# Removal stage of a four-layer graph kernel: codes of far row blocks as a bias from counts, own columns of ten graphs by VectorE, far codes ahead of the flag's wait

## The diff under test

Three things change in the removal stage.

- Codes: in blocks 0 to 3 TensorE no longer multiplies the row blocks beyond the next one with the table of ones; what they add to the code is the same for all columns, so it is the count of the row beyond, which TensorE sums with one-column matmuls (`row_counts_beyond`), VectorE turns into a bias, and ScalarE adds as it reads the codes out, now one graph at a time instead of four.
- Own columns: for the last 4, 3, 2 and 1 graphs of blocks 0, 1, 2 and 3 VectorE multiplies the bits in place with one instruction; `current` skips these graphs on TensorE and ScalarE.
- `far_codes` of the first three graphs of a block is issued by TensorE ahead of its wait for the flag instead of behind it.

```diff
@@ -490,6 +490,8 @@
     B, N, NB = z.B, z.N, z.NB
     R, SLOW, RING, TF = FAST_ROUNDS, P, 3, 5
     T8 = K["T8"]
+    SPLIT = 4
+    by_vector = [4, 3, 2, 1] + [0] * (NB - 4)
     first, second, third = range(0, 3), range(3, 6), range(6, 8)
 
     def own_pieces(nb):
@@ -509,6 +511,8 @@
         dist = [s.sb(f"dist{i}", [P, N], F16) for i in range(TF)]
         w = s.sb("w", [P, 19, B], F32)
         y16 = s.sb("y16", [P, B], F16)
+        beyond = [s.sb(f"beyond{i}", [P, B], F32) for i in range(2)]
+        bias_ready, own_ready = s.sem("bias_ready"), s.sem("own_ready")
         row = norm_buffers(s.sb, s.sem, "n", NB)
         first_h = s.sem("first_h")
         ev, sp_ = s.sb("ev", [P, B], BF16), s.sb("sparse", [P, B], BF16)
@@ -534,6 +538,15 @@
         def column(name, nb, b):
             return K[name][:, b * NB + nb:b * NB + nb + 1]
 
+        def current_number(nb, b):
+            return sum(B - k for k in by_vector[:nb]) + b + 1
+
+        def own_number(nb, b):
+            return sum(by_vector[:nb]) + b - (B - by_vector[nb]) + 1
+
+        def beyond_counts(nb):
+            return pl[:, 16 + nb, :]
+
         def wide(nb):
             return 2 * P if nb < NB - 1 else P
 
@@ -570,7 +583,7 @@
                     n0 = nb * P
                     for e in range(4):
                         b = 4 * c + e
-                        blocks = list(range(nb + 1, NB)) + [nb]
+                        blocks = (list(range(nb + 1, NB)) if nb >= SPLIT else [nb + 1]) + [nb]
                         for mb in blocks:
                             k = P if mb == nb else wide(nb)
                             u0 = N - P if mb == nb else N - 2 * P if mb == nb + 1 else 0
@@ -583,9 +596,14 @@
                 def row_counts(nb):
 
                     for b in range(B):
-                        for mb in range(nb, NB):
-                            mm = add(pl[:, nb, b:b + 1], T8[:, b, mb, nb * P:(nb + 1) * P], K["ones8"][:, 0:1])
-                    return mm
+                        for mb in range(nb, NB if nb >= SPLIT else nb + 2):
+                            add(pl[:, nb, b:b + 1], T8[:, b, mb, nb * P:(nb + 1) * P], K["ones8"][:, 0:1])
+
+                def row_counts_beyond(nb):
+
+                    for b in range(B):
+                        for mb in range(nb + 2, NB):
+                            add(beyond_counts(nb)[:, b:b + 1], T8[:, b, mb, nb * P:(nb + 1) * P], K["ones8"][:, 0:1])
 
                 def near_counts(nb):
                     for b in range(B):
@@ -608,6 +626,8 @@
                 def current(nb, graphs):
 
                     for b in graphs:
+                        if b >= B - by_vector[nb]:
+                            continue
                         pe.wait_ge(far_stay, nb * B + b + 1)
                         n0 = nb * P
                         o = take()
@@ -618,7 +638,10 @@
 
                 def far_counts(nb, graphs):
                     for b in graphs:
-                        pe.wait_ge(cur_ready, nb * B + b + 1)
+                        if b >= B - by_vector[nb]:
+                            pe.wait_ge(own_ready, own_number(nb, b))
+                        else:
+                            pe.wait_ge(cur_ready, current_number(nb, b))
                         for jb in range(nb + 2, NB):
                             add(pl[:, jb, b:b + 1], T8[:, b, nb, jb * P:(jb + 1) * P], K["ones8"][:, 0:1])
 
@@ -640,7 +663,10 @@
                     mm.then_inc(done, 1)
 
                 pe.wait_ge(pl_clear, 1)
-                row_counts(0).then_inc(pl_summed, 1)
+                row_counts_beyond(0)
+                row_counts(0)
+                row_counts_beyond(1)
+                pe.drain().then_inc(pl_summed, 1)
                 for c in range(B // 4):
                     codes(0, c)
                 for nb in range(NB):
@@ -653,6 +679,8 @@
                             if more:
                                 near_counts(nb)
                                 row_counts(nb + 1)
+                            if nb + 2 < SPLIT:
+                                row_counts_beyond(nb + 2)
                             if nb > 0:
                                 far_codes(prev, second)
                                 current(prev, first)
@@ -675,13 +703,12 @@
                         far_counts(prev, third)
                     if more:
                         pe.drain().then_inc(pl_summed, 1)
+                        far_codes(nb, first)
                     pe.wait_ge(flag_ready, nb + 1)
                     go = pe.value_load(flag_bits, min_val=0, max_val=FLAG_MAX)
                     with pe.If(go > 0):
                         with pe.Fori(0, SLOW) as k:
                             lost(nb, spans, spar, shit, k + 1, slost)
-                    if more:
-                        far_codes(nb, first)
 
             @block.scalar
             def _(act):
@@ -695,9 +722,18 @@
                     return ring[q % RING]
 
                 def codes(nb, c):
+                    if nb < SPLIT:
+                        act.wait_ge(bias_ready, nb + 1)
                     o = take()
-                    a.activation(cand[nb % 2][:, 4 * c:4 * c + 4, 0:wide(nb)], o[:].rearrange("p (e k) -> p e k", e=4)[:, :, 0:wide(nb)],
-                                 ACT.Identity, bias=minus4096[:, 0:1]).then_inc(cand_ready, 1)
+                    if nb < SPLIT:
+                        for e in range(4):
+                            b = 4 * c + e
+                            last = a.activation(cand[nb % 2][:, b, 0:wide(nb)], o[:, e * 2 * P:e * 2 * P + wide(nb)],
+                                                ACT.Identity, bias=beyond[nb % 2][:, b:b + 1])
+                        last.then_inc(cand_ready, 1)
+                    else:
+                        a.activation(cand[nb % 2][:, 4 * c:4 * c + 4, 0:wide(nb)], o[:].rearrange("p (e k) -> p e k", e=4)[:, :, 0:wide(nb)],
+                                     ACT.Identity, bias=minus4096[:, 0:1]).then_inc(cand_ready, 1)
                     act.drain().then_inc(ring_free, 1)
 
                 def distances(nb, graphs):
@@ -808,7 +846,10 @@
                     dve.drain()
                     v.tensor_tensor(shift[nb % 2][:], near, u, ALU.add)
                     v.tensor_tensor(of_block("kb", nb), b2, a1, ALU.subtract)
-                    v.tensor_copy(s1, pk[:, 1, :])
+                    if nb + 1 < SPLIT:
+                        v.scalar_tensor_tensor(s1, pk[:, 1, :], 4096.0, beyond[(nb + 1) % 2][:], ALU.subtract, ALU.subtract)
+                    else:
+                        v.tensor_copy(s1, pk[:, 1, :])
                     dve.drain()
 
                 def candidates(nb, h):
@@ -828,7 +869,12 @@
                         if nb < NB - 1:
                             if nb > 0:
                                 dve.wait_ge(stay_stored[b], 16 * nb)
-                                dve.wait_ge(cur_ready, n - B + 1)
+                                if b < B - by_vector[nb - 1]:
+                                    dve.wait_ge(cur_ready, current_number(nb - 1, b))
+                            if b >= B - by_vector[nb]:
+                                rest = T8[:, b, nb, n0:N]
+                                v.scalar_tensor_tensor(rest, d[:, 0:N - n0], column("kd", nb, b), rest, ALU.not_equal, ALU.mult,
+                                                       saturate=False).then_inc(own_ready, 1)
                             v.tensor_scalar(stays[:, b, 0:N - n0], d[:, 0:N - n0], column("kd", nb, b), None,
                                             ALU.not_equal, saturate=False).then_inc(far_stay, 1)
                         else:
@@ -836,6 +882,8 @@
                             v.scalar_tensor_tensor(diag, d[:, 0:P], column("kd", nb, b), diag, ALU.not_equal, ALU.mult, saturate=False)\
                                 .then_inc(far_stay, 1)
 
+                dve.wait_ge(pl_summed, 1)
+                v.tensor_scalar(beyond[0][:], beyond_counts(0), -4096.0, None, ALU.add).then_inc(bias_ready, 1)
                 norm_mean(nc, dve, K["X"][:, 0:NB, :], row)
                 norm_scale(nc, dve, row, 0)
                 for h in range(2):
@@ -847,7 +895,9 @@
                     if nb > 0:
                         v.tensor_tensor(base, pl[:, nb, :], s1, ALU.subtract)
                     else:
-                        v.tensor_copy(base, pl[:, 0, :])
+                        v.scalar_tensor_tensor(base, pl[:, 0, :], 4096.0, beyond[0][:], ALU.add, ALU.add)
+                    if nb + 1 < SPLIT:
+                        v.tensor_scalar(beyond[(nb + 1) % 2][:], beyond_counts(nb + 1), -4096.0, None, ALU.add).then_inc(bias_ready, 1)
                     dve.drain()
                     limits(nb)
                     for k in range(R):
```

## What the kernel has to compute

```python
def step(carry, n):
    row = jnp.take(carry, n, axis=0)
    nbi = row.astype(jnp.int32)
    num = jnp.sum(nbi)
    sf = jnp.where(num > T_DIL, (num + K_DIL - 1) // K_DIL, 1)     # 10, 2
    rank = jnp.cumsum(nbi)
    rm = row & (rank % sf == 0)
    rm = jnp.where((mask_b[n] != 0) & (num > 1), rm, False)
    keep = ~rm
    carry = carry.at[n].set(row & keep)
    carry = carry.at[:, n].set(carry[:, n] & keep)
    return (carry, None)
```

## Where the time went without the edit

| | |
|---|---|
| measured, median of 3 runs | 1330.38 us (1329.29 to 1331.5) |
| the profiled execution's own time | 1330.83 us |
| its span | 1329.1 us |
| granted TensorE clock, mean | 0.96 |
| busy: TensorE, VectorE, ScalarE | 91%, 60%, 45% |
| end of the fixed rounds of the first and the last block | 178.6 and 350.8 us |
| ScalarE reading codes of four graphs, 1024 elements a row | 1114 ns |
| ScalarE on 128 elements a row | 401 ns |

### Profiler output for the unedited kernel

How to read it: one execution, slowest core, us unless ns; L and a number is a source line. 1 busy time by engine, 2 the same in 40 slices (tenths; PEclk the granted TensorE clock), 3 DMA queues, 4 the chain that set the end, 5 groups by cost and what they waited for, 6 DMA issues and landing times. The chain is left out here.

```text
span 1329.1 us, 29132 instructions
## 1 busy us (share of the span) xinstructions
PE 1204.1 (91%) x10849; PEld 1033.7 (78%) x10849; DVE 791.4 (60%) x2835; ACT 595.4 (45%) x1519; POOL 114.8 (9%) x129
## 2 busy tenths in 40 slices
PE   4999799988598999998989999899998899998998
PEld 4999666655377787777869999799998599996554
DVE  5999455566655655565542544444536466676983
ACT  4888246766644454454322333404343432332441
POOL 4432000000000000000000000023323010110000
PEclk9999889987599999999989999999999899999999
DMA  9977011111235665446324756036757335462931
GB/s 323 314 262 278 2 23 27 28 19 22 73 155 222 229 248 200 183 191 244 126 89 174 301 219 274 1 120 246 282 211 285 127 127 207 186 241 84 407 96 48
DMA packets 105523, 229.06 MB, mean 172 GB/s; under 512 B 34529, under 2 KB 53153, under 8 KB 105377
## 3 DMA queue, kind: packets, MB, share of 16 engines
q1 hardware_dynamic: 104656, 227.07, 46.3%
q10 hardware_dynamic: 720, 0.07, 0.0%
HBM read 185.70 MB, written 37.75 MB: 168 GB/s over the span
## 5 line engine op out<-in xcount | busy, mean ns | idle before, releaser
L1371 PE MATMUL lay_acc<-lay_z,k_otheradj 128*128 128x128 f32 x1024 | 118.3, 277 | 0.0
L1371 PEld LDWEIGHTS lay_acc<-lay_z,k_otheradj 128*128 128x128 f32 x1024 | 117.1, 194 | 0.0
L1371 PE MATMUL lay_acc<-lay_z,k_keepadj 128*128 128x128 f32 x1024 | 117.0, 275 | 0.0
L1371 PEld LDWEIGHTS lay_acc<-lay_z,k_keepadj 128*128 128x128 f32 x1024 | 115.6, 192 | 0.0
L1419 ACT ACTIVATE lay_junk<-lay_o 128x128 bf16<-128x128 f32 x128 | 37.7, 295 | 124.2 <-DVEq L1508 123.9
L1102 ACT ACTIVATE fuse_dist<-fuse_prank,k_kb 128x512 f16<-128x512 f32 (+2 forms) x96 | 55.2, 575 | 76.1 <-PE fuse_prank L993 72.9
L1485 DVE TENSOR_TENSOR lay_o<-lay_ring,k_vec 128x512 f32<-128x512 f32 x32 | 22.1, 692 | 106.2 <-PE lay_ring L1364 106.2
L1465 POOL TENSOR_TENSOR lay_bl<-k_vec,k_mask 128x256 f32<-128x256 f32 x32 | 21.2, 664 | 617.9 <-DVEq L1498 614.2
L993 PE MATMUL fuse_prank<-k_fore,k_T 128*128 128x128 fp8e5 (+3 forms) x416 | 63.3, 291 | 10.5 <-PEq L140 7.2
L333 PE MATMUL att_acc<-att_rhs,att_adjT 128*128 128x130 f32 x512 | 59.8, 280 | 13.9 <-POOLq L285 12.3
L333 PEld LDWEIGHTS att_acc<-att_rhs,att_adjT 128*128 128x128 f32 x512 | 59.1, 195 | 14.4 <-POOLq L285 12.4
(11 more groups left out here) (288 smaller groups left out, 2722.4 us busy)
## 6 DMA issues: line engine op xcount, KB each, us to landing
k_keepadj<-in_adj_cols SPq DMA_DIRECT2D x28, 1024.0 KB, 9.1
k_keepadj<-keptT SPq DMA_DIRECT2D x12, 2048.0 KB, 10.8
k_otheradj<-keptT SPq DMA_DIRECT2D x12, 2048.0 KB, 11.5
att_adjT<-in_adj_cols SPq DMA_DIRECT2D x16, 1024.0 KB, 8.2
k_otheradj<-in_adj_cols SPq DMA_DIRECT2D x16, 1024.0 KB, 10.5
keptT<-k_keepadj SPq DMA_DIRECT2D x16, 1024.0 KB, 4.6
keptT<-k_otheradj SPq DMA_DIRECT2D x16, 1024.0 KB, 4.3
lay_rowf<-in_adj_rows SPq DMA_DIRECT2D x32, 512.0 KB, 14.6
```

The source lines that it names most:

```text
L1371: mm = t.matmul(acc[i % 2][k][:, ib % HB, :], adjT[i % 2][:, jb, ib * P:(ib + 1) * P], zz[i % 2][:, jb, :], start=(jb == 0), stop=(jb == N ...
```

## Measured

The edit saved 1.3% of the run time.

The changed kernel takes 1313.16 us (median of 4 runs, 1311.1 to 1315.19) against 1330.14 us for the kernel before in the same comparison: ratio 0.9871, 95% interval 0.985 to 0.9893, 17.0 us faster. The forecast was 1311 us with a range of 1299 to 1322, and faster.

The account below looks back on a forecast made before the run. TensorE bounds the removal stage from 200 to 270 us, rounds between VectorE and TensorE from 305 us on. Code, identity-matmul and flag-wait savings total 29 us of TensorE's path; with a third lost, 19 us remain: 1311 us, range 1299 to 1322.

Parts of the forecast that it names:

- What bounds the stage: Removal stage: TensorE binds between 200 and 270 us; from 305 us on, rounds between VectorE and TensorE bind.
- The codes: Blocks 1 to 3: 96 code matmuls removed at 0.13 us, 12.3 us; block 0: 48 removed, 8.2 us, some 3 taken back.
- 5 off the start: Block 0: 48 of 56 code matmuls go, 8.2 us; earlier counts and the wait for the bias take back some 3.
- common reduction by a third: Whole stage: a third of the 29 us gain on TensorE's path is let be lost, leaving 19 us.
- way to the other side: Removal stage: VectorE multiplies, split ScalarE codes and TensorE's 0.68 clock in blocks 2 and 3 give 1335 us; slower 0.04.
- The own columns: Ten graphs by VectorE: TensorE is spared 7.6 us; multiplies cost VectorE 1.0 to 1.4 us each, 10 to 14 us.
- The flag's wait: TensorE idles about 1 us in each of seven blocks, now covered by far codes; 4 us counted.
- The rival: Removal rounds: multiplies add 14 us, split codes delay candidates 6 us, TensorE's clock falls to 0.68; slower 0.04.
- 6 us for the split ScalarE codes: Removal stage: ScalarE codes, read out split, delay the candidates by 6 us.
- end at 1335 us: Whole kernel: finishing time if multiplies, delayed candidates and the 0.68 clock in blocks 2 and 3 all strike; slower 0.04.

## Review

### Why the prediction was right, and which of its terms were not

**The main cause.** TensorE bounds blocks 0 to 3 of the removal stage, and each of the three parts takes work or a wait from its path there. This was read from kernels with all eight combinations of the three parts: the bias from counts, the own columns by VectorE, the early far codes. A block is timed from the end of the fixed rounds of the block before to the end of its own, and block 0 from the first count matmul. By medians the bias is worth most: it takes 7.1, 7.1, 12.2 and 10.8 us off, put alone, on the early far codes, on the own columns and on both; 9.3 in the mean. The early far codes take 3.8, 3.8, 6.6 and 5.2 off (mean 4.9), the own columns 0.3, 3.0, 5.4 and 6.8 (mean 3.9). That is 18.1 together for 17.0 measured; the kernels were timed in three comparisons, in which the kernel before took 1330.14, 1330.88 and 1330.99 us. In the traces the stage, from its first count to its last fixed round, shrank from 204.0 to 185.5 us, and the parts add up in it: the bias 9.7 alone and 8.9 on top of the others, the early far codes 5.7 and 5.0, the own columns 4.6 and 5.0. What remains between stage and medians lies outside the stage (the time behind it is 976.6 to 981.5 us in the eight profiled executions) and in which execution was profiled.

**What bounds the stage: right.** The prediction read TensorE as the bound from 200 to 270 us (33.4 and 31.8 us busy of 35) and VectorE's rounds from 305 us on. Blocks 1 to 3 shrank by 10.7 us in the whole change, blocks 4 to 7, which hold 81 us, by 1.0.

**The codes: the count was right, the price and the share that comes through were not.** The forecast took 12.3 us off later blocks (96 matmuls at 0.13) and 5 off the start, 17 to 18 us before its common reduction by a third. The bias brought 9 of the stage. The 0.13 us was read from a group of six that takes 0.77 us, and that includes how long the last one is in the pipeline. The next matmul starts 0.60 us after the group's start, and by the kernel's loop one of the six has only 128 columns (the block's own; the line merges it in), so 256 columns cost 0.11 us and 96 of them about 10.5:

```profile
198.46 0.77 PE L577 MATMUL rem_ring<-k_back,k_T 128*128 128x256 fp8e5 x6
199.06 0.27 PE L579 MATMUL rem_ring<-k_T,k_big 128*128 128x256 fp8e5 x1
```

The work for a block's codes is done in the block before it, so 40 of the 96 later matmuls also fall in block 0. By the forecast's prices that block should have lost about 10 us, by 0.11 a matmul about 9, and it lost 6.2 (mean of four pairs of kernels with and without the bias). At its start the parameters of the first round came 15.9 us after the first count before and 12.9 after, 2.9 us earlier instead of 5. TensorE had ended its codes at 159.0 us before and at 155.0 after, 4.6 us earlier counted from the first count, so the forecast's 5 us for the start was about right for TensorE; but the chain had moved to the other two engines. VectorE and ScalarE at the start of the changed kernel, from the timeline:

```profile
150.31 0.17 DVE L886 TENSOR_SCALAR rem_beyond<-rem_pl 128x8 f32<-128x8 f32 x1 [3.05 <-PEq L669]
150.39 1.63 DVE L92 BATCH_NORM_STATS2 rem_n_part<-k_X 128x6 f32<-128x128 f32 x8
152.10 0.64 DVE L95 BATCH_NORM_AGGREGATE rem_n_pair<-rem_n_part 128x2 f32<-128x6 f32 x8
```

```profile
152.88 1.28 ACT L113 ACT_TABLE_LOAD   x1 [14.07 <-DVE rem_n_pair L95]
154.17 0.30 ACT L113 ACTIVATE rem_n_stat<-rem_n_pair,k_eps 128x8 f32<-128x8 f32 x1
154.38 1.55 ACT L731 ACTIVATE rem_cand<-rem_ring,rem_beyond 128x256 f16<-128x256 f32 x4
156.10 1.57 ACT L731 ACTIVATE rem_cand<-rem_ring,rem_beyond 128x256 f16<-128x256 f32 x4 [0.17 <-issue]
```

VectorE waits 3.05 us for the counts before it makes the bias, and the layer norm's mean stands behind that wait in its order. ScalarE waits for the mean and loads its table at 152.88 us, 5.6 us after the first count; before it did so at 149.00, 2.3 us after. It starts reading the last codes at 156.10 us, 1.1 us after TensorE has made them, where before it waited for TensorE; and the read takes 1.57 us in four pieces instead of 1.11 in one. These two are 1.5 of the 1.7 us by which the parameters gained less than TensorE's codes. TensorE then sits for the parameters:

```profile
PE rem_pk L655 <- DVE rem_ev L823: 5.5, 1, 5.5
```

Before that wait was 3.8 us. That the mean ahead of the bias would give some of this back is argued from these lines and was not tried. The 1.28 us of the table load agree with the 1283 ns that the Trainium skill gives ("ScalarE: Activation LUTs", What ACT_TABLE_LOAD costs).

In blocks 1 and 2 the bias spares TensorE 32 and 24 matmuls, 3.5 and 2.6 us at 0.11; it shortened them by 2.3 and 0.2, again the mean of four pairs. In block 2 the clock was lower in these kernels. Windows of block 2 (busy us with instructions of TensorE, its weight loads, VectorE, ScalarE, GpSimd; granted clock, DMA share, GB/s) without the bias, the kernel before, then the one with early far codes alone:

```profile
213.30:243.08 29.78, 27.97 (x363) 19.38 (x363) 17.36 (x94) 20.05 (x27) 0.00 (x0) 0.94 0.18 29
```

```profile
211.36:239.36 28.00, 26.86 (x363) 18.92 (x363) 17.28 (x94) 19.84 (x27) 0.00 (x0) 1.00 0.19 30
```

and with it (the bias alone, then bias and early far codes):

```profile
203.15:233.01 29.86, 26.26 (x315) 16.78 (x315) 17.52 (x95) 21.39 (x33) 0.00 (x0) 0.89 0.18 29
```

```profile
201.62:230.84 29.22, 26.61 (x315) 16.90 (x315) 17.43 (x96) 21.39 (x33) 0.00 (x0) 0.88 0.18 29
```

The second of each has 48 recorded matmuls fewer with the bias (363 to 315) and only 0.25 us less busy time, since the clock was 0.88 instead of 1.00. All four kernels with the bias have 0.87 to 0.89 in block 2, the four without it 0.88 (own columns alone), 0.94, 0.94 and 1.00. That fewer matmuls bring the lower clock fits these rows and isn't proven by them. The forecast had the falling clock only as its way to the other side; it belongs in the likely case.

**The own columns: price right, loss understated.** The multiplies were put at 1.0 to 1.4 us each, 10 to 14 in all, and take 0.89 to 1.28 each, 11.5 in all. Of the 7.6 us that TensorE is spared, some 4 come through. In block 1 of the changed kernel the own columns took 4.4 us of busy time from TensorE and 1.0 us from the block, since VectorE, with 22.3 of 28.5 us busy, held TensorE up. The waits bear this out: TensorE's wait of 1.6 us for a round's parameters is in that block in both kernels that have the bias and the own columns, and in none that has only one of the two. The block itself gained 2.5 and 3.0 us from the own columns without the bias, and -0.1 and 1.0 with it, where the -0.1 came with a clock of 0.88 against 0.95. That their median alone came out at nothing is not settled: its executions spread over 8 us, mostly with their mean granted clock, and the one with a trace is the fastest. In the one pair in which both traces lie near their medians (bias alone, bias and own columns) the stage gained 3.9 us.

**The flag's wait: total about right, place wrong.** The forecast counted 1 us of idle time in each of seven blocks, 4 us in all before its reduction. The early far codes bring 4.9 us of the stage, of which 4.6 in blocks 1 to 3 (both the mean of four pairs), and next to nothing in blocks 4 to 7, where VectorE's rounds bind whenever the far codes come. In block 1 the far codes started 2.15 us after the flag's sum before, of which the move leaves 0.27: 1.9 us saved, close to the 2.15 us by which the block shrank in the mean of four pairs. The matmuls behind the gap ran at a clock of 0.62 (30 of them took 6.41 us), and with the early far codes alone at 1.00 (4.72 us); but with the bias or the own columns beside the early far codes they took 6.04 and 6.18 us, so the better clock doesn't come with the move each time.

**The sum.** The forecast took 29 us from TensorE's path and let a third be lost, a share for which it had no working. The stage kept 18.6 of the 29 us, the medians 17.0, so a third to two fifths were lost. That 1311 lay 2 us from 1313.16 owes something to the codes being overrated before the cut (17 for 9) while the flag's wait, cut like the rest, was underrated (2.7 for 4.9). So far the closeness is luck. The rival, slower through VectorE's multiplies in the rounds, was a real effect of 3.4 us in block 1 (the block shrank 1.0 where TensorE was spared 4.4) and not of 14; its 6 us for the split ScalarE codes are 0.4 us for each read of four graphs (1.55 against 1.11). Its end at 1335 us has no full working: 29 us off and 20 back would give 1321, and what the clock was to cost isn't priced.

### What to carry to other kernels

Where the bounding engine is relieved in a chain of rounds, cost the relief block by block and cap it at the slack of the next engine: in block 1 VectorE had risen to 22.3 of 28.5 us and three quarters of the own columns' relief ended as a wait for it. A new wait put ahead of unrelated work in an engine's list delays that work too: here the layer norm behind the wait for the counts came 3.3 us later, and of the 4.6 us by which TensorE had the first codes ready earlier 2.9 reached the first round (1.1 us of the difference is ScalarE, held up by the norm, reading late; moving the norm was not tried). The length of a merged group of matmuls is not their price: take the distance from its start to the next one's. Moving independent work ahead of a wait, here one moved call, paid 4.9 us in the mean, more than the ten multiplies that took the own columns off TensorE.

### What the runs showed of the hardware

- The granted clock of TensorE moves between its two levels within the stage: in the kernel after, the stretches from 200 to 204 and from 228 to 232 us, right behind block ends with their one-column matmuls and waits, show 0.50 (1.2 GHz), and those from 240 to 252 us, with long code and identity matmuls, 1.00 (2.4 GHz). The last block before, with TensorE busy 9.28 of 15.68 us, ran at 0.50 throughout. With less work on TensorE the mean clock of block 0 was 0.66, and 0.79 before. The Trainium skill ("TensorE: Matmul & The Clock Gate", HAM oscillation — how this bites in real kernels) describes a clock that drops again in a kernel whose TensorE waits between bursts; the trace agrees for the kernel before, with the 0.62 between 180 and 184 us behind a 1.98 us gap, though the waits here are for other engines and not for DMA. That it isn't the whole of it shows with the early far codes alone: TensorE was busy 4.00 of the 4 us from 188 to 192, at a clock of 0.72.
- Back-to-back matmuls of 512 columns start 0.215 us apart at full clock (184.28, 184.50, 184.71, 184.93 us in the kernel after), which agrees with the 215.7 ns of the same page (Wait — 56ns, not 53.3ns?).
- VectorE's multiply of f16 and 8-bit operands into 8 bits takes 1.03 us more per 1000 elements a row (1281 ns for 1024, 886 for 640), the compare with one f16 source and an 8-bit output 0.52 (750 ns for 1024, 549 for 640). The Trainium skill ("VectorE: DVE Perf Modes", Side-by-side: where the cycles go for N=2048 bf16) has one element a cycle at 0.96 GHz for everything that misses a faster mode; the multiply agrees with it.
